# Turning the down projection's results of blocks 0 to 5 by VectorE squares and a trip through memory, with their dense product one step later

## The chip, the cores and the metric

The kernel runs on one core of a Trainium2 chip. The metric is the device time of one execution in microseconds (us); lower is better. Five engines work side by side: TensorE (PE in the rows; PEld is its weight load), VectorE (DVE), ScalarE (ACT), GpSimd (POOL) and SyncE (SP), whose queue issues nearly all transfers here.

## The reference, cut to what matters

1024 tokens (32 batches of 32) with 512 features go through a gated layer with adapters and then through a dense layer with masks:

```python
gate = lora_add(x @ W_gate.T, x, A_gate, B_gate)      # 512 -> 1376
up   = lora_add(x @ W_up.T, x, A_up, B_up)
act  = silu(gate) * up
down = lora_add(act @ W_down.T, act, A_down, B_down)  # 1376 -> 512
dots = softmax(down @ centroids.T / 0.1)              # 64 clusters
hits = dots > 0.01
query_sel, cluster_sel = any(hits, axis=1), any(hits, axis=0)
dense = down @ weight.T + bias                        # 512 -> 512
out  = x + where(query_sel[:, None] & cluster_sel[assignments][None, :], dense, 0)
```

Which adapter a batch uses is given by an index. `cluster_sel` needs the hits of all tokens, so the masks come last.

## The kernel before, in words

The tokens are eight blocks of 128. All large products are float32 split into a high and a low part, so each product is three matmuls: ScalarE makes the high part by a copy (`split_hi`, line 254), VectorE the low part by a subtraction (`split_lo`, line 257).

**Phase 1** (to about 155 us) makes gate and up in four pairs of blocks by three column thirds. VectorE turns the activations within 32 by 32 squares (line 697), SP writes them to memory (`turn_out`, line 318) and reads them back with the squares in their turned places (`turn_in`, line 331, eight reads for a third of two blocks).

**Phase 2** is `step(n, q)`, once for each block n from 0 to 7. In step n TensorE makes the down product of block n (lines 974 ff., chunks k = 0 to 10 of the 1376 inputs in `down`). Between them it runs the chain of block m = n - 1: `td_transpose(m)` (line 981) turns the adapter's small product; `lora_down(m)` (line 989) adds the adapter to the down result of block m; ScalarE copies that result from PSUM to `down_flat` (`copy_down`, line 565); `down_transpose(m)` (line 996) turns it, 128 by 128, four times, into bank 7; ScalarE and VectorE split what came out (`dnT_part_hi`, line 570, and `dnT_part_lo`, line 764); and `dense(m)` (line 1002) multiplies it by the dense weights and the centroids. The order of TensorE in step n is written by hand:

```python
down(n, q, 0, 4, first).then_inc(d_group, 1)
if chain: td_transpose(m)
down(n, q, 4, 6, first)
if chain: lora_down(m, qm)
down(n, q, 6, 8, first).then_inc(d_group, 1)
if chain: down_transpose(m)
down(n, q, 8, FC, first).then_inc(d_group, 1)
if chain and not last: dense(m)
```

Step n starts only when the down adapter of block n is split (`ad_lo`, n + 1 of them). The activations of block n + 1 are split during step n, in three groups (`at_group_hi`, `at_group_lo`); the third waits until step n has done its last chunk. VectorE ends its step with the evacuation of the dense results (`evacuate_first`, lines 769 and 771, `evacuate_second`, line 775) and opens the next with `td_chain` (lines 756 to 760), which `td_transpose` waits for.

All engines and queues keep the order in which their program is written. SP's order around the change is: the last two groups of turned reads (lines 375 to 382, with `load_xres(1)` and the four reads of `load_ad(1, 3)` between them), then `load_xres(2)`, and then for n = 3 to 6 `load_ad` (four reads, each with a register load ahead of it, line 285) and `load_xres(n)` (line 357, which waits until VectorE has split the third activation group of block n). On GpSimd's queue `bias_and_x` (line 431) adds bias to what `load_xres` brought.

After step 7 a tail (lines 1056 to 1095) does the dense product of blocks 6 and 7, the hits and the masks. VectorE's softmax runs in three parts (`SOFT`), the first for blocks 0 to 5, during step 7.

Of the kernel before, what the change touches and what calls it, by code (L numbers as in the profile page):

```python
# [31 lines left out]
P = 128  # L32
# [11 lines left out]
SQ = 32  # L44
# [12 lines left out]
B_HOME = [1, 0, 1]  # L57
SOFT = [(0, BLOCKS - 2), (BLOCKS - 2, BLOCKS - 1), (BLOCKS - 1, BLOCKS)]
WARM_UPS = 42
# [7 lines left out]
def build(nc, xT, x_tok, idx, idx_rows, wgu, wdT, ffnT, a_gu, a_dn, b_gu, b_dn, bias, assign, out):  # L67
    ctx = ExitStack()

    def sb(name, shape, dt=F32):  # L70
        return ctx.enter_context(nc.sbuf_tensor(name, shape, dt))

    def sem(name):
        return ctx.enter_context(nc.semaphore(name))
# [16 lines left out]
    t_T = sb("t_T", [P, 2, 2, P], F32R)  # L91
    ident = sb("ident", [P, P])
    turned = nc.dram_tensor("turned", [BLOCKS, P, FC * P], F32).ap()
    own_half = wd_raw[:, 0:2 * P].rearrange("p (g b t) -> p g b t", g=2, b=BPB)
# [29 lines left out]
    down_sb = x_raw[:, 0, :, :]  # L124
    down_flat = down_sb.rearrange("p c t -> p (c t)")
    td_masked = t_masked[:, 0, 0:RB].rearrange("p (b r) -> p b r", b=BPB)
    td_split = t_masked[:, 1, :].rearrange("p (s r) -> p s r", s=2)
# [3 lines left out]
    def scratch(n):  # L131
# [41 lines left out]
    ones_ready = sem("ones_ready")  # L173
    down_half = sem("down_half")
    onehot_ready, max_done, shifted, exp_done, sum_done, hits_ready, query_ready = (sem(n) for n in (
        "onehot_ready", "max_done", "shifted", "exp_done", "sum_done", "hits_ready", "query_ready"))
# [95 lines left out]
    def _(sp):  # L272
# [108 lines left out]
        load_ad(1, 3)  # L381
        turn_in(THIRDS * i + 2)
        load_xres(2)
        for n in range(3, BLOCKS - 1):
            sp.wait_ge(ad_lo, n)
            load_ad((n + 1) % 2, n + 1)
            load_xres(n)
        load_xres(BLOCKS - 1)
# [66 lines left out]
    def _(act):  # L455
# [101 lines left out]
        def copy_td_T(m):  # L557
            act.wait_ge(tdT_done, m + 1)
            act.activation(td_T, bank[7][:, 0:P], ACT.Copy).then_inc(tdT_copied, 1)  # L559

        def copy_down(m, qm, halves=(0, 1)):
            act.wait_ge(bd_done, m + 1)
            for half in halves:
                ps, hs = h_cols(qm, half)
                last = act.activation(down_flat[:, hs], bank[2 * qm + half][:, ps], ACT.Copy)
            last.then_inc(down_copied, 1)

        def dnT_part_hi(m):
            act.wait_ge(downT_done, m + 1)
            split_hi(act, dnT_split[:, 0, :], bank[7][:, :]).then_inc(dnT_hi, 1)  # L570
# [5 lines left out]

        def step(n, q, loads, thirds):
# [12 lines left out]
            at_group_hi(n + 1, 2)  # L590
# [19 lines left out]
        for k in range(1, 3):  # L610
            act.wait_ge(d_group, k + 1)
            at_group_hi(1, k)
        with act.Fori(0, PAIRS - 1) as i:
# [4 lines left out]
        copy_td_T(m)  # L618
        copy_down(m, 0)
        exp(0)  # L620
        dnT_part_hi(m)
        bd_part_hi(n, 1)

        copy_td_T(n)
        copy_down(n, 1, halves=(1,))
        for part in range(2):
            act.wait_ge(downT_done, n + 1 + part)
            split_hi(act, last_dnT[:, 0, last_half(part)], bank[LAST_T[part]][:, 0:H // 2]).then_inc(dnT_hi, 1)
        exp(1)
        exp(2)  # L630


# [10 lines left out]
    def _(dve):  # L643
# [110 lines left out]
        def td_chain(m, qm):  # L754
# [5 lines left out]
            dve.tensor_tensor(td_split[:, 1, :], td_masked.rearrange("p b r -> p (b r)"), td_split[:, 0, :], ALU.subtract).then_inc(td_ready, 1)  # L760

        def dnT_part_lo(m):
            dve.wait_ge(dnT_hi, m + 1)
            split_lo(dve, dnT_split[:, 1, :], bank[7][:, :], dnT_split[:, 0, :]).then_inc(dnT_lo, 1)
# [11 lines left out]

        def step(n, q):
# [50 lines left out]
        dve.wait_ge(consts, 9)  # L828
        with dve.Fori(0, PAIRS - 1) as i:
# [5 lines left out]
        dve.wait_ge(logits_out, m)  # L835
        soften(0, logits[:, 0:m, :])
        decide(0)
        ask(0)
        dnT_part_lo(m)
        bd_part_lo(n, 1)  # L840

# [5 lines left out]
        dve.wait_ge(logits_out, n)  # L847
        soften(1, logits[:, m:n, :])
# [4 lines left out]
        decide(1)  # L853
        ask(1)
        dve.wait_ge(last_logits, 1)
        soften(2, bank[LAST_LOGITS][:, 0:CLUSTERS].unsqueeze(1))
        evacuate_second(m)
        decide(2)
        ask(2)
        dve.wait_ge(count_done, 1)  # L860
        dve.tensor_scalar(cluster_sel[:, :], bank[COUNTS][0:CLUSTERS, 0:P], 0.0, None, ALU.is_gt).then_inc(sel_ready, 1)
# [11 lines left out]
    def _(pe):  # L873
# [142 lines left out]

        def step(n, q, chain=True, first=False, last=False):
# [43 lines left out]
        dense_part(0, 0, 3)  # L1061
        pe.wait_ge(hits_ready, 1)
        for k in range(m):
# [19 lines left out]
        for k in (m, n):  # L1083
            pe.wait_ge(hits_ready, 2 + k - m)
            counted = count_hits(k)
# [51 lines left out]
```

## Time and profile before

| | us |
|---|---|
| median of 3 runs | 270.83 (270.08 to 271.31) |
| the profiled execution, its own time | 270.43 |
| its span in the trace | 268.6 |
| TensorE busy | 257.4 (96% of the span) |
| VectorE busy | 132.5 (49%) |
| ScalarE busy | 96.9 (36%) |
| GpSimd busy | 50.2 (19%) |

Rows of the trace give a start and a duration in microseconds. The span is what the trace covers; the execution's time is 1.83 us longer. A row of the timeline that ends in x8 has merged eight instructions; a bracket tells how long the engine had been idle before and whom it waited for. Line numbers are those of the kernel before; lines 254 and 257 are helpers, so there the tiles tell which step it is.

### The profile page before, as it was taken

How to read it: one execution, taken by the hardware profiler on the slowest of the kernel's cores; microseconds unless marked ns; L12 is line 12 of the kernel's file. 1: busy time of each engine (PE TensorE's matmuls, PEld its weight loads, DVE VectorE, ACT ScalarE, POOL GpSimd, SP SyncE). 2: the span in 40 equal slices, each digit the busy share in tenths (PEclk: the TensorE clock that was granted, in tenths of full speed). 3: DMA queues.
4: the chain of work that ended last, by engine and by line, in shares of the span. 5: the costliest groups of instructions: out<-in, count | busy, mean ns of one | idle time of the engine just before them, and what ended most of it. 6: DMA issues, size and time to landing. Idle time of an engine off the chain costs nothing.

```text
span 268.6 us, 4746 instructions
## 1 busy us (share of the span) xinstructions
PE 257.4 (96%) x1639; PEld 231.4 (86%) x1639; DVE 132.5 (49%) x244; ACT 96.9 (36%) x176; POOL 50.2 (19%) x55
## 2 busy tenths in 40 slices
PE   7998999999999999999999999999999999999990
PEld 7686888878798877988788998999999999999970
DVE  2729537414237050561374983537552545264675
ACT  4765425111323030440435773515151524242343
POOL 3406104310053000232000423122212111111000
PEclk9999999999999999999999999999999999999998
DMA  6988745844769746298256365551403040111008
GB/s 177 312 286 279 254 137 163 244 139 111 224 187 301 211 148 184 96 257 240 71 144 208 132 204 170 140 140 40 133 0 132 0 132 9 70 37 44 0 2 312
DMA packets 39953, 40.77 MB, mean 152 GB/s; under 512 B 8290, under 2 KB 29794, under 8 KB 39938
## 3 DMA queue, kind: packets, MB, share of 16 engines
q1 hardware_dynamic: 37216, 32.33, 39.7%
q0 software_dynamic: 2432, 7.74, 9.4%
q10 hardware_dynamic: 290, 0.52, 0.6%
q8 instruction: 7, 0.11, 0.2%
q14 instruction: 8, 0.07, 0.1%
HBM read 32.71 MB, written 7.86 MB: 151 GB/s over the span
## 4 chain that ended last, share of the span: by engine, by line
PE 84%; SPq 5%; DVE 3%; DMA 3%; ACT 2%; issue 2%; ACTq 0%; DVEq 0%
PE bank L885 41%; PE bank L974 22%; PE bank L1002 9%; PE bank L902 6%; PE bank L879 3%; DMA act_T<-wgu 2%; PE bank L989 1%; SPq L284 1%; SPq L331 1%; SPq L285 1%; PE bank L996 1%; ACT bank L639 1%; DMA wd_raw<-assign 1%; DVE b_split L257 1%; DVE act_stage L693 0%
## 5 line engine op out<-in xcount | busy, mean ns | idle before, releaser
L885 PE MATMUL bank<-w_split,x_split 128*128 128x512 f32 (+1 forms) x576 | 123.0, 371 | 0.9 <-DVE w_split L257 0.6
L885 PEld LDWEIGHTS bank<-w_split,x_split 128*128 128x128 f32 x576 | 101.9, 188 | 19.7 <-issue 3.7
L974 PE MATMUL bank<-w_split,b_split 128*128 128x288 f32 (+1 forms) x336 | 49.1, 298 | 0.0
L974 PEld LDWEIGHTS bank<-w_split,b_split 128*128 128x128 f32 (+1 forms) x336 | 45.2, 188 | 0.0
L424 POOL DMA_INDIRECT b_raw<-b_gu,half_rows x24 | 25.4, 1057 | 94.6 <-DVE b_split L257 74.3
L693 DVE TENSOR_TENSOR act_stage<-act_stage,bank 128x512 f32<-128x512 f32 (+1 forms) x24 | 14.8, 641 | 51.6 <-PE bank L902 47.1
L491 ACT ACTIVATE act_stage<-bank 128x512 f32<-128x512 f32 (+1 forms) x24 | 13.0, 562 | 68.7 <-PE bank L902 62.5
L974 PE MATMUL bank<-w_split,at_first 128*128 128x288 f32 x192 | 26.8, 295 | 0.0
L974 PEld LDWEIGHTS bank<-w_split,at_first 128*128 128x128 f32 x192 | 25.8, 188 | 0.2 <-issue 0.2
L1002 PE MATMUL bank<-w_split,b_split 128*128 128x288 f32 x168 | 24.3, 297 | 0.0
L1002 PEld LDWEIGHTS bank<-w_split,b_split 128*128 128x128 f32 x168 | 22.8, 188 | 0.2 <-DVE b_split L257 0.2
L257 DVE TENSOR_TENSOR b_split<-act_T,b_split 128x512 fp32r<-128x512 f32 (+2 forms) x24 | 11.1, 489 | 18.1 <-ACT b_split L254 17.7
L902 PE MATMUL bank<-b_split,t_T 64*128 64x512 f32 (+1 forms) x144 | 18.2, 384 | 1.2 <-DVE b_split L257 1.2
L902 PEld LDWEIGHTS bank<-b_split,t_T 64*128 64x128 f32 x144 | 12.3, 184 | 6.3 <-issue 5.0
L559 ACT ACTIVATE t_T<-bank 128x128 fp32r<-128x128 f32 x8 | 2.2, 278 | 40.7 <-PE bank L981 40.7
L446 POOL DMA_INDIRECT b_raw<-b_dn,b_rows x8 | 8.4, 1052 | 42.0 <-DVE x_split L257 41.7
L257 DVE TENSOR_TENSOR b_split<-b_raw,b_split 128x1024 fp32r<-128x1024 f32 (+1 forms) x12 | 13.0, 1086 | 5.8 <-ACT b_split L254 5.8
L431 POOL TENSOR_TENSOR act_T<-wd_raw,act_T 128x512 f32<-128x512 f32 x8 | 10.4, 1301 | 28.0 <-DMA act_T<-x_tok 28.0
L254 ACT ACTIVATE b_split<-b_raw 128x1024 fp32r<-128x1024 f32 (+1 forms) x12 | 11.6, 969 | 10.6 <-DMA b_raw<-b_gu,half_rows 10.5
L257 DVE TENSOR_TENSOR w_split<-act_T,w_split 128x512 fp32r<-128x512 f32 (+2 forms) x16 | 13.3, 872 | 2.9 <-ACT w_split L254 2.8
L697 DVE STREAM_TRANSPOSE act_stage<-act_stage 128x512 f32<-128x512 f32 (+1 forms) x24 | 14.5, 643 | 0.0
L254 ACT ACTIVATE w_split<-act_T 128x512 fp32r<-128x512 f32 (+2 forms) x16 | 12.1, 775 | 6.2 <-DMA act_T<-wgu 5.9
(88 smaller groups left out, 200.6 us busy)
## 6 DMA issues: line engine op xcount, KB each, us to landing
turned<-act_stage SPq DMA_DIRECT2D x8, 512.0 KB, 3.0
act_T<-turned SPq DMA_DIRECT2D x64, 64.0 KB
wd_raw<-wdT SPq DMA_DIRECT2D x5, 512.0 KB, 4.6
x_raw<-xT SPq DMA_DIRECT2D x8, 256.0 KB, 3.1
a_raw<-a_gu SPq DMA_DIRECT2D x32, 64.0 KB, 2.3
act_T<-wgu SPq DMA_DIRECT2D x4, 512.0 KB, 5.4
act_T<-x_tok SPq DMA_DIRECT2D x8, 256.0 KB, 2.6
out<-act_T SPq DMA_DIRECT2D x8, 256.0 KB, 2.2
```

The source lines that it names most:

```text
L254: return eng.activation(dst, src, ACT.Copy)
L257: return eng.tensor_tensor(dst, src, hi.bitcast(F32), ALU.subtract)
L424: pool.indirect_dma_start(out=b_raw[:, B_HOME[j], u * w:(u + 1) * w], out_offset=None, in_=b_gu[j].rearrange("r (g n) -> (r g) n", g=2), i ...
L431: pool.tensor_tensor(act_T[:, m, 0:H], bias_rep, act_T[:, m, H:2 * H], ALU.add).then_inc(xb_ready, 1)
L446: pool.indirect_dma_start(out=bd_raw, out_offset=None, in_=b_dn, in_offset=bass.IndirectOffsetOnAxis(ap=b_rows[:, n:n + 1], axis=0)).then_ ...
L491: act.activation(stage_squares(j, u), acc_squares(j, 0, u), ACT.Silu).then_inc(silu_done, 1)
L693: dve.tensor_tensor(stage, stage, acc_squares(j, 1, u), ALU.mult).then_inc(act_done, 1)
L697: dve.transpose(flat, flat).then_inc(act_turned, 1)
L885: last = pe.matmul(acc(j, gu, u), x_part(u, xs, c), w_part(j, c, ws, gu), start=(c == 0 and (xs, ws) == (0, 0)), stop=False)
L902: last = pe.matmul(acc(j, gu, u), t_T[own, u, ts, :], b_split[own, v, bs, u * w:(u + 1) * w], start=False, stop=(bs == 1))
L974: last = pe.matmul(bank[2 * q + half][:, 0:HALF], at_part(as_, k, k + 1)[0:r, :], wd_split[0:r, k, ws, wd_cols(q, half)], start=(k == 0 an ...
L1002: last = pe.matmul(bank[4 + half][:, 0:cols], stationary[:, ds_, c * P:(c + 1) * P], ffn_split[:, c, ws, half * HALF:half * HALF + cols], ...
```

## The change

The four TensorE transposes of the down result stay for blocks 6 and 7 only. For blocks 0 to 5 VectorE turns `down_flat` within squares of 32 by 32 into `down_sq`, SP writes that to memory in one transfer and reads it back in four, into `down_flat` itself, and ScalarE and VectorE split it from there. The dense product of block m moves from the end of step m + 1 to the middle of step m + 2. `copy_down` of the next block waits until the turned block has been split, because both use `down_flat`. Steps 1 and 2 are written out ahead of the loops, and the softmax runs in four parts.

```diff
+    down_turned = nc.dram_tensor("down_turned", [BLOCKS, P, H], F32).ap()
+    down_sq = x_raw[:, 1, :, :].rearrange("p c t -> p (c t)")
...
+        def turn_down_out(m):
+            sp.wait_ge(down_sq_ready, m + 1)
+            sp.dma_start(down_turned[m], down_sq).then_inc(down_out, 16)
+        def turn_down_in(m):
+            sp.wait_ge(down_out, 16 * m + 16)
+            for k in range(BPB):
+                sp.dma_start(down_flat[k * SQ:(k + 1) * SQ, :].rearrange("r (i f) -> r i f", i=BPB),
+                             down_turned[m, :, k * P:(k + 1) * P].rearrange("(i r) f -> r i f", r=SQ)).then_inc(down_in, 16)
+        turn_down_out(0)
         load_xres(2)
-        for n in range(3, BLOCKS - 1):
-            sp.wait_ge(ad_lo, n)
-            load_ad((n + 1) % 2, n + 1)
-            load_xres(n)
+        turn_down_in(0)
+        for n in range(3, BLOCKS):
+            turn_down_out(n - 2)
+            if n < BLOCKS - 1:
+                sp.wait_ge(ad_lo, n)
+                load_ad((n + 1) % 2, n + 1)
+                load_xres(n)
+            turn_down_in(n - 2)
         load_xres(BLOCKS - 1)
...
+        def dnT_turned_hi(m):        # ScalarE
+            act.wait_ge(down_in, 16 * BPB * (m + 1))
+            split_hi(act, dnT_split[:, 0, :]..., down_flat...).then_inc(dnT_hi, 1)
         def copy_down(m, qm, halves=(0, 1)):
             act.wait_ge(bd_done, m + 1)
+            if not isinstance(m, int) or m:
+                act.wait_ge(dnT_lo, m)
...
             at_group_hi(n + 1, 0)
+            if turned_down:
+                dnT_turned_hi(m - 1)
             copy_down(m, qm)
             act.wait_ge(d_group, 3 * n + 2)
             at_group_hi(n + 1, 1)
-            dnT_part_hi(m)
...
+        def turn_down(m):            # VectorE
+            dve.wait_ge(down_copied, m + 1)
+            if not isinstance(m, int) or m:
+                dve.wait_ge(down_out, 16 * m)
+            dve.transpose(down_sq.rearrange("p (m k c) -> p m k c", m=BPB, k=HC),
+                          down_flat.rearrange("p (k m r) -> p m k r", k=HC, r=SQ)).then_inc(down_sq_ready, 1)
+        def dnT_turned_lo(m):
+            dve.wait_ge(dnT_hi, m + 1)
+            split_lo(dve, dnT_split[:, 1, :]..., down_flat..., dnT_split[:, 0, :]...).then_inc(dnT_lo, 1)
...
             td_chain(m, qm)
             at_group_lo(n + 1, 0)
+            if turned_down:
+                dnT_turned_lo(m - 1)
             at_group_lo(n + 1, 1)
-            dnT_part_lo(m)
+            turn_down(m)
             ad_part_lo(n + 1, qm)
             bd_part_lo(n, q)
             at_group_lo(n + 1, 2)
-            evacuate_first(m)
-            evacuate_second(m)
+            if turned_down:
+                evacuate_first(m - 1)
+                evacuate_second(m - 1)
...
             down(n, q, 6, 8, first).then_inc(d_group, 1)
-            if chain:
+            if last:
                 down_transpose(m)
+            if chain and dense_behind:
+                dense(m - 1)
             pe.wait_ge(at_lo, 3 * n + 3)
             down(n, q, 8, FC, first).then_inc(d_group, 1)
-            if chain and not last:
-                dense(m)
...
-        with pe.Fori(0, PAIRS - 1) as i:
+        step(1, 1, dense_behind=False)
+        step(2, 0)
+        with pe.Fori(1, PAIRS - 1) as i:
```

In the tail's lead (step 7) VectorE's order becomes: `td_chain(6)`, softmax of blocks 0 to 4, `dnT_turned_lo(5)`, its decision and query, `bd_part_lo(7)`, the evacuation of block 5, the start of block 5's softmax, `dnT_part_lo(6)`, its decision and query.

## Rows read from the trace of the kernel before

**Rows 1.** Page, part 1: busy us of TensorE and its share of the span.
```profile
PE 257.4 (96%) x1639; PEld 231.4 (86%) x1639; DVE 132.5 (49%) x244; ACT 96.9 (36%) x176; POOL 50.2 (19%) x55
```

**Rows 2.** Windows, step 3: length, busy us by engine, granted clock, DMA share, GB/s.
```profile
189.39:202.32 12.93, 12.93 (x101) 12.93 (x100) 6.77 (x13) 4.50 (x10) 2.37 (x2) 1.00 0.19 62
```

**Rows 3.** Chain of waits in order of time, step 3: start, us, what.
```profile
189.68 3.18 PE bank L974 x24
192.86 0.11 PE bank L981
192.97 1.58 PE bank L974 x12
194.56 0.48 PE bank L989 x4
195.04 1.58 PE bank L974 x12
196.62 0.44 PE bank L996 x4
197.06 2.37 PE bank L974 x18
199.43 3.19 PE bank L1002 x24
```

**Rows 4.** Timeline of steps 1 and 2: TensorE's loads, VectorE's adapter split, SP's queue.
```profile
170.71 2.41 PEld L974 LDWEIGHTS bank<-w_split,b_split 128*128 128x128 f32 x18
...
172.86 4.85 SPq L331 DMA_DIRECT2D act_T<-turned  x8
173.21 0.88 DVE L257 TENSOR_TENSOR w_split<-a_raw,w_split 128x704 fp32r<-128x704 f32 x1
...
177.81 0.38 SPq L357 DMA_DIRECT2D act_T<-x_tok  x1
```

**Rows 5.** Timeline of SP's queue alone, before step 1: start and issue time of transfers.
```profile
157.96 0.47 SPq L357 DMA_DIRECT2D act_T<-x_tok  x1
158.53 4.01 SPq L331 DMA_DIRECT2D act_T<-turned  x8
162.58 0.56 SPq L377 DMA_DIRECT2D wd_raw<-assign  x1
164.11 3.68 SPq L331 DMA_DIRECT2D act_T<-turned  x8
```

**Rows 6.** One line's transfers, `load_xres` (L357): time to landing over all eight.
```profile
DMA to landing us min/median/max: 2.6/2.6/4.2
```

**Rows 7.** Timeline of step 4: splits, the copy of the down result, SP's queue.
```profile
201.01 0.34 SPq L357 DMA_DIRECT2D act_T<-x_tok  x1
...
202.17 3.59 SPq L285 DMA_DIRECT2D a_raw<-a_dn  x4
...
206.14 0.63 ACT L254 ACTIVATE at_first<-act_T 128x512 fp32r x1
206.93 0.69 DVE L257 TENSOR_TENSOR at_first<-act_T,at_first 128x512 fp32r<-128x512 f32 x1 [3.09 <-ACT at_first L254]
...
208.01 0.66 ACT L565 ACTIVATE x_raw<-bank 128x224 f32<-128x224 f32 x2 [1.24 <-PE bank L989]
```

**Rows 8.** One line's instructions, VectorE's square transposes (L697): ns min/median/max.
```profile
L697 DVE STREAM_TRANSPOSE act_stage<-act_stage x24: 530/670/709, 27.2 to 155.9; 128x512 f32<-128x512 f32 x16, 128x384 f32<-128x384 f32 x8
```

**Rows 9.** Timeline, VectorE between steps 3 and 4: third split, evacuation, adapter chain.
```profile
200.32 0.62 DVE L257 TENSOR_TENSOR b_split<-act_T,b_split 128x256 fp32r<-128x256 f32 x2
...
202.76 0.46 DVE L775 TENSOR_TENSOR act_T<-act_T,bank 128x288 f32 x1 [1.02 <-PE bank L1002]
...
203.61 0.23 DVE L760 TENSOR_TENSOR t_masked<-t_masked 128x64 f32<-128x64 f32 x1
```

**Rows 10.** Timeline of step 2: GpSimd's addition and VectorE's split beside it.
```profile
180.97 1.29 POOL L431 TENSOR_TENSOR act_T<-wd_raw,act_T 128x512 f32<-128x512 f32 x1 [4.90 <-DMA act_T<-x_tok]
181.04 1.76 DVE L257 TENSOR_TENSOR at_first<-act_T,at_first 128x512 fp32r<-128x512 f32 x1 [3.04 <-ACT at_first L254]
```

More of the change, by code:

```diff
@@ L57 @@
 B_HOME = [1, 0, 1]
-SOFT = [(0, BLOCKS - 2), (BLOCKS - 2, BLOCKS - 1), (BLOCKS - 1, BLOCKS)]
+SOFT = [(0, BLOCKS - 3), (BLOCKS - 3, BLOCKS - 2), (BLOCKS - 2, BLOCKS - 1), (BLOCKS - 1, BLOCKS)]
 WARM_UPS = 42
@@ L174, in build @@
     down_half = sem("down_half")
+    down_sq_ready, down_out, down_in = sem("down_sq_ready"), sem("down_out"), sem("down_in")
     onehot_ready, max_done, shifted, exp_done, sum_done, hits_ready, query_ready = (sem(n) for n in (
@@ L559, in copy_td_T @@
             act.activation(td_T, bank[7][:, 0:P], ACT.Copy).then_inc(tdT_copied, 1)
+        def dnT_turned_hi(m):
+            act.wait_ge(down_in, 16 * BPB * (m + 1))
+            split_hi(act, dnT_split[:, 0, :].rearrange("p (k i c) -> p k i c", k=HC, i=BPB),
+                     down_flat.rearrange("p (i k c) -> p k i c", i=BPB, k=HC)).then_inc(dnT_hi, 1)
         def copy_down(m, qm, halves=(0, 1)):
             act.wait_ge(bd_done, m + 1)
+            if not isinstance(m, int) or m:
+                act.wait_ge(dnT_lo, m)
             for half in halves:
@@ L568, in dnT_part_hi @@
         def dnT_part_hi(m):
-            act.wait_ge(downT_done, m + 1)
+            act.wait_ge(downT_done, 1)
+            act.wait_ge(dense_done, 2 * m)
             split_hi(act, dnT_split[:, 0, :], bank[7][:, :]).then_inc(dnT_hi, 1)
@@ L575, in exp, with step @@
             act.activation(expd[:, n0:n1, :], expd[:, n0:n1, :], ACT.Exp, scale=1.0 / TEMPERATURE).then_inc(exp_done, 1)
-        def step(n, q, loads, thirds):
+        def step(n, q, loads, thirds, turned_down=True):
             m, qm = n - 1, 1 - q
@@ L612, in _ @@
             at_group_hi(1, k)
-        with act.Fori(0, PAIRS - 1) as i:
+        step(1, 1, 2, 2 * THIRDS, turned_down=False)
+        step(2, 0, 2, 2 * THIRDS)
+        with act.Fori(1, PAIRS - 1) as i:
             for q in (1, 0):
@@ L618, in _ @@
         copy_td_T(m)
+        dnT_turned_hi(m - 1)
+        exp(0)
         copy_down(m, 0)
-        exp(0)
+        bd_part_hi(n, 1)
         dnT_part_hi(m)
-        bd_part_hi(n, 1)
+        exp(1)
         copy_td_T(n)
@@ L626, in _ @@
         for part in range(2):
-            act.wait_ge(downT_done, n + 1 + part)
+            act.wait_ge(downT_done, 2 + part)
             split_hi(act, last_dnT[:, 0, last_half(part)], bank[LAST_T[part]][:, 0:H // 2]).then_inc(dnT_hi, 1)
-        exp(1)
         exp(2)
+        exp(3)
         act.wait_ge(rowmask_done, 1)
@@ L760, in td_chain @@
             dve.tensor_tensor(td_split[:, 1, :], td_masked.rearrange("p b r -> p (b r)"), td_split[:, 0, :], ALU.subtract).then_inc(td_ready, 1)
+        def turn_down(m):
[6 more added lines that the diff above has]
+            dve.wait_ge(dnT_hi, m + 1)
+            split_lo(dve, dnT_split[:, 1, :].rearrange("p (k i c) -> p k i c", k=HC, i=BPB),
+                     down_flat.rearrange("p (i k c) -> p k i c", i=BPB, k=HC),
+                     dnT_split[:, 0, :].rearrange("p (k i c) -> p k i c", k=HC, i=BPB)).then_inc(dnT_lo, 1)
         def dnT_part_lo(m):
@@ L775, in evacuate_second, with step @@
             dve.tensor_tensor(act_T[:, m, 0:HALF], act_T[:, m, 0:HALF], bank[4][:, 0:HALF], ALU.add).then_inc(dense_out, 1)
-        def step(n, q):
+        def step(n, q, turned_down=True):
             m, qm = n - 1, 1 - q
@@ L828, in _ @@
         dve.wait_ge(consts, 9)
-        with dve.Fori(0, PAIRS - 1) as i:
+        step(1, 1, turned_down=False)
+        step(2, 0)
+        with dve.Fori(1, PAIRS - 1) as i:
             for q in (1, 0):
@@ L834, in _ @@
         td_chain(m, 0)
-        dve.wait_ge(logits_out, m)
-        soften(0, logits[:, 0:m, :])
+        dve.wait_ge(logits_out, m - 1)
+        soften(0, logits[:, 0:m - 1, :])
+        dnT_turned_lo(m - 1)
         decide(0)
         ask(0)
+        bd_part_lo(n, 1)
+        evacuate_first(m - 1)
+        evacuate_second(m - 1)
+        dve.wait_ge(logits_out, m)
+        soften(1, logits[:, m - 1:m, :])
         dnT_part_lo(m)
-        bd_part_lo(n, 1)
+        decide(1)
+        ask(1)
         td_chain(n, 1)
@@ L847, in _ @@
         dve.wait_ge(logits_out, n)
-        soften(1, logits[:, m:n, :])
+        soften(2, logits[:, m:n, :])
         for part in range(2):
@@ L852, in _ @@
             split_lo(dve, last_dnT[:, 1, cols], bank[LAST_T[part]][:, 0:H // 2], last_dnT[:, 0, cols]).then_inc(dnT_lo, 1)
[L853 to L857, printed above, removed]
         decide(2)
         ask(2)
+        dve.wait_ge(last_logits, 1)
+        soften(3, bank[LAST_LOGITS][:, 0:CLUSTERS].unsqueeze(1))
+        evacuate_second(m)
+        decide(3)
+        ask(3)
         dve.wait_ge(count_done, 1)
@@ L1015, in count_hits, with step @@
             return pe.matmul(bank[COUNTS][0:CLUSTERS, 0:P], hits[:, n, :], ones[:, :], start=(n == 0), stop=(n == BLOCKS - 1))
-        def step(n, q, chain=True, first=False, last=False):
+        def step(n, q, chain=True, first=False, last=False, dense_behind=True):
             m, qm = n - 1, 1 - q
@@ L1049, in _ @@
         pe.wait_ge(act_done, 2 * STEPS)
-        with pe.Fori(0, PAIRS - 1) as i:
+        step(1, 1, dense_behind=False)
+        step(2, 0)
+        with pe.Fori(1, PAIRS - 1) as i:
             for q in (1, 0):
@@ L1061, in _ @@
         dense_part(0, 0, 3)
-        pe.wait_ge(hits_ready, 1)
+        pe.wait_ge(hits_ready, 2)
         for k in range(m):
@@ L1083, in _ @@
         for k in (m, n):
-            pe.wait_ge(hits_ready, 2 + k - m)
+            pe.wait_ge(hits_ready, 3 + k - m)
             counted = count_hits(k)
```

## The prediction

> **What bounds the kernel now.** The page comes first: TensorE is busy for 257.4 us of the span [rows 1]. The windows then show phase 2 by itself: in step 3 TensorE is busy for all 12.93 us, VectorE and ScalarE for about half or a third [rows 2]. The chain of waits confirms it: through steps 2 to 7 it runs on TensorE alone, and its pieces give the step's make-up [rows 3]. Chunks 0 to 3 take 3.18 us, the small transpose 0.11, chunks 4 and 5 1.58, the adapter 0.48, chunks 6 and 7 1.58, the four transposes of the down result 0.44, chunks 8 to 10 2.37 and the dense product 3.19. So a microsecond taken off TensorE here is a microsecond won, as long as nothing else ends later.
>
> **What is removed.** Six blocks lose their four transposes: 6 x 0.44 = 2.64 us of TensorE [rows 3]. A step of the new order needs 12.93 - 0.44 = 12.49 us of TensorE. That is all that there is to win; dense products are moved, not saved, and step 7, which had none, now has that of block 5. Nothing falls due to the split of the turned result: it costs VectorE and ScalarE what it did, and SP's and VectorE's new work is priced by whom it holds up.
>
> **The opening: block 0.** Step 1 has neither transposes nor a dense product now. Its last chunks' loads began at 170.71 and took 2.41 [rows 4]; 0.44 earlier they end at 172.68. Step 2 needs the adapter split that ends at 173.21 + 0.88 = 174.09 [rows 4]; the square transpose takes the place of a subtraction of about its length ahead of it, so step 2 begins some 1.4 us late. Without any wait TensorE would come to `dense(0)` 6.93 us (the first five pieces [rows 3]) after 172.68, at 179.6.
>
> When is `dense(0)` ready? VectorE has the squares by about 173.3, but SP is then issuing the eight reads of the last third, from 172.86 to 177.71, with `load_xres(2)` behind them at 177.81 [rows 4]. `turn_down_out(0)` stands between the two, so it is issued at 177.76. The diff does not touch what SP does before that. No row shows a write of this size. The nearest is `load_xres`, also 256 KB: 2.6 us to landing, 4.2 at most [rows 6]. I take 2.6, the median, as hardly anything is in flight beside it: 180.4. SP waits for it, then issues four reads. Eight of that form take 3.68 to 4.85 us, so one each 0.5 us [rows 4, 5]. The eight that began at 158.53 had been issued by 162.54, the last at about 162.1; SP, which waits for them, went on at 164.11, so a read lands about 2.0 us after its issue [rows 5]. The four begin at 180.4, 180.9, 181.4 and 181.9, and the last lands at 183.9. ScalarE's high part takes 0.63, the gap to VectorE 0.16 (206.14 + 0.63 to 206.93), the low part 0.69 [rows 7]; with 0.1 of wake-ups that is 1.6, and `dense(0)` starts at 185.5. TensorE idles 185.5 - 179.6 = 5.9 us in all, the 1.4 at step 2's start among them. Bounds: a write that lands in 2.0 gives 5.3, one in 4.2 gives 7.5.
>
> **Blocks 1 to 4: a loop through SP.** `copy_down` of block m waits until block m - 1, read back into the same tile, is split. That closes a loop, from one landing to the next. From landing to squares: high part, gap and low part 1.6; `copy_down` 0.66; behind it ScalarE's second activation group 0.63, the gap 0.16 and VectorE's subtraction 0.69, which stand ahead of `turn_down` on their engines (same shapes as [rows 7]); the square transpose 0.67 [rows 8]. Less about 0.1 of overlap this is 4.3 us. From squares to landing: the write is issued in 0.4; then SP does the four adapter reads of `load_ad`, from the end of `load_xres` at 201.35 to 205.76, 4.4 us with the register loads [rows 7]; `load_xres` 0.4; and four reads, the last 1.5 after the first, with 2.0 to land. The write lands beside `load_ad`, so it adds nothing. That is 8.7. One round takes 13.0 us against 12.49 of TensorE, so SP's list sets the pace, and each of the four rounds from `dense(0)` to `dense(4)` adds 0.5: 2.0 us. Bounds: nothing, if the round falls under 12.49, as TensorE then sets the pace; and 1.7 a round if the last read lands as late as the slowest `load_xres`, 4.2 instead of 2.0 and partly overlapped with it.
>
> **The rest.** At a step's end VectorE now has the third split, the evacuation and the adapter chain in a row. The split ended at 200.94, 1.5 after the last chunk (199.43 [rows 3]); one copy of up to 0.46 and then 202.76 to 203.84, 1.1, end 3.1 after it [rows 9], and TensorE wants the chain's result after 3.18 [rows 3]: nothing to 0.3 us, hidden in the loop except in step 7, where I put 0.2. Block 5's reads have no `load_ad` ahead of them and come in time: squares 4.3 after the landing, then about 6 to the next, while `dense(5)` is due some 14 later. For the tail `dnT_part_lo(6)` must follow `dense(5)`, an evacuation (0.46) and a short softmax start within the 2.37 us of chunks 8 to 10; I cost it at nothing, and if that cover is gone up to 0.5.
>
> **The sum.** +5.9 + 2.0 + 0.2 - 2.64 = +5.5 us. The profiled execution took 270.43 (span 268.6 and 1.83 around it), 0.4 below the median of 270.83; on the median the forecast is 276.3.
>
> **Where a rule speaks against the change.** A VectorE subtraction that begins 0.07 us after GpSimd's addition takes 1.76 us [rows 10] where the same shape takes 0.69 [rows 7], and ends after the addition does. The low part of the turned result is such a subtraction now: its input lay in PSUM before. The Trainium skill, "SBUF — State Buffer", section "Who interferes with whom", states that a VectorE instruction with two SBUF inputs waits for a GpSimd instruction that reads SBUF, and one with a single SBUF input does not; the trace agrees [rows 10]. In the new order `load_xres` goes out just ahead of the four reads, and GpSimd adds as soon as it lands. With 2.6 to landing the addition covers 2.8 to 4.1 us after its issue, and the subtraction starts at about 4.8 (last read issued at 1.9, landed 3.9, high part 0.63): no meeting. With 4.2, the value of the one at 157.96 with reads right behind it [rows 5, 6], it covers 4.4 to 5.7, and they meet.
>
> **Rivals.** (a) *The addition in the way*: if they meet, the low part ends up to 1.07 later (1.76 - 0.69) in each round, and it is in the loop: 4 x 1.0 = +4, 280.3. For it speaks the order of the issues, against it that the shortest and the median landing are both 2.6 [rows 6]. (b) *The opening alone*: if the round trip fits in 12.49, because reads land in 1.5 or SP goes through `load_ad` faster, the steps run at TensorE's pace: 5.9 + 0.2 - 2.64 = +3.5, 274.3. The margin is only 0.5. (c) *Faster*: the trips are all hidden and only the transposes go: 268.2. This decides at `dense(0)`: it would have to be ready by about 181, 4.5 us ahead of my working, which needs the write to leave while SP still issues the reads of the last third. Each later step has slack enough on paper, VectorE and ScalarE being half idle; SP's queue [rows 4] speaks against the first. That the change does not do what it says I leave out: four transposes in each of steps 1 to 7 make 28, and the code keeps those of step 7.
>
> **Chances.** My working, near 276.3: 0.53; (a) 0.2; (b) 0.21; (c) 0.04; no change, an opening half hidden, 0.02. Half a per cent, 1.35 us, is about what can be told from no change here. So slower 0.94, same 0.02, faster 0.04. The range takes in (b) with the shorter opening, 5.3 - 2.64 = +2.7, and (a) with some of the longer one, +10: 273.4 to 281.
>
> **What would show it.** L996 only in step 7, 4 times. TensorE idle for about 4.4 us ahead of the first dense product, released by the low part's subtraction, at about 181 to 185.5; 1.4 before it at step 2's start. SP's write of block 0 directly behind the last L331. From there a distance of some 13.0 us from one dense product's start to the next, with an idle of 0.3 to 0.6 ahead of each, on SP's order of write, four adapter reads, `load_xres`, four reads. For (a): a subtraction of over 1 us into `b_split` from `x_raw` beside L431. For (b): 12.5 between dense products and no wait on them. A first dense product near 180 would make the forecast wrong at once, as would a fall of the granted clock, 1.00 through step 3 [rows 2], in the long idle.

## The result, and the profile after

The changed kernel took 278.01 us (median of 4, 277.50 to 279.24) against 270.67 for the kernel before in the same session (4 runs): a ratio of 1.0277, 95% interval 1.0252 to 1.0302. It is slower, as forecast, by 7.3 us and not by 5.5. Two later sessions ran it again, unaltered, at 277.29 and 277.38 us. The profiled execution took 279.24, with a span of 277.5.

In the profile after, old line numbers read as follows: L974 is L1031 (down chunks), L981 is L1038 (small transpose), L996 is L1053 (the four transposes), L1002 is L1059 (dense), L331 is L334, L357 is L360, L285 is L288 with its register load, L254 is L257 (ScalarE's high parts), L257 is L260 (VectorE's low parts), L431 is L450. In the kernels of the experiments lines move by a few more; the tiles tell which step a row is. New are L389 (the write of the squares), L394 (the four reads) and L798 (the square transpose).

The page's first part answers to [rows 1]: TensorE is busy for longer although 24 matmuls are gone.

```profile
PE 259.9 (94%) x1615; PEld 232.2 (84%) x1615; DVE 135.4 (49%) x255; ACT 97.1 (35%) x177; POOL 50.3 (18%) x55
```

The timeline after, from step 2 on (start, duration, engine, line; in brackets the idle time ahead and its releaser):

```profile
174.33 0.70 DVE L798 STREAM_TRANSPOSE x_raw<-x_raw 128x512 f32<-128x512 f32 x1
174.63 4.32 SPq L334 DMA_DIRECT2D act_T<-turned  x8
175.85 3.48 PE L1031 MATMUL bank<-w_split,at_first 128*128 128x288 f32 x24 [1.41 <-DVE w_split L260]
178.99 0.43 SPq L389 DMA_DIRECT2D down_turned<-x_raw  x1
181.54 1.75 SPq L394 DMA_DIRECT2D x_raw<-down_turned  x4
184.89 0.63 ACT L257 ACTIVATE b_split<-x_raw 128x512 fp32r<-128x512 f32 x1 [4.62 <-DMA x_raw<-down_turned]
185.55 0.69 DVE L260 TENSOR_TENSOR b_split<-x_raw,b_split 128x512 fp32r<-128x512 f32 x1 [4.56 <-ACT b_split L257]
186.30 6.13 PE L1059 MATMUL bank<-w_split,b_split 128*128 128x288 f32 x24 [3.20 <-DVE b_split L260]
188.88 0.34 SPq L389 DMA_DIRECT2D down_turned<-x_raw  x1
190.07 3.64 SPq L288 DMA_DIRECT2D a_raw<-a_dn  x4
196.21 0.34 SPq L360 DMA_DIRECT2D act_T<-x_tok  x1
196.60 1.85 SPq L394 DMA_DIRECT2D x_raw<-down_turned  x4
...
217.63 0.34 SPq L389 DMA_DIRECT2D down_turned<-x_raw  x1
218.78 3.63 SPq L288 DMA_DIRECT2D a_raw<-a_dn  x4
222.51 0.37 SPq L360 DMA_DIRECT2D act_T<-x_tok  x1
222.93 1.85 SPq L394 DMA_DIRECT2D x_raw<-down_turned  x4
227.86 3.44 PE L1059 MATMUL bank<-w_split,b_split 128*128 128x288 f32 x24 [0.16 <-DVE b_split L260]
...
241.18 3.46 PE L1059 MATMUL bank<-w_split,b_split 128*128 128x288 f32 x24 [0.53 <-DVE b_split L260]
...
251.16 1.30 POOL L450 TENSOR_TENSOR act_T<-wd_raw,act_T 128x512 f32<-128x512 f32 x1 [4.69 <-DMA act_T<-x_tok]
251.21 1.80 DVE L260 TENSOR_TENSOR b_split<-x_raw,b_split 128x512 fp32r<-128x512 f32 x1 [0.34 <-ACT b_split L257]
```

Read the opening first. VectorE has the squares at 175.03, but SP issues the last third's eight reads until 178.95, and only then the write. SP goes on with the reads 2.55 us after the write's issue began. TensorE waits 1.41 us at step 2's start and 3.20 ahead of `dense(0)`. Then a later round: the write at 217.63, the four adapter reads, `load_xres`, the four reads from 222.93, and the dense product at 227.86, behind an idle of 0.16. Its rows stand as the prediction listed them. The first round differs in one place: `load_xres`, which follows the adapter reads within 0.1 us in the later round, comes only at 196.21, 2.5 us after their end at 193.71.

TensorE's waits in steps 1 to 7 (what waited, for whom; total us, times, longest) are few:

```profile
PE bank L1059 <- DVE b_split L260: 4.1, 4, 3.2
PE bank L1031 <- DVE w_split L260: 1.4, 1, 1.4
PE bank L1038 <- DVE t_masked L792: 0.9, 1, 0.9
```

What is to be found is 279.24 - 270.43 = 8.8 us and the 2.64 saved, 11.4 in all. The first two of these rows, the waits that the change made, come to 5.5. The windows around `dense(0)` show what else there is (length, busy us of PE, PEld, DVE, ACT and POOL, then the granted clock, DMA share, GB/s):

```profile
183.00:184.00 1.00, 0.10 (x1) 0.00 (x0) 0.00 (x0) 0.00 (x0) 0.86 (x1) 1.00 0.54 147
184.00:185.00 1.00, 0.00 (x0) 0.00 (x0) 0.00 (x0) 0.11 (x1) 0.41 (x1) 1.00 0.25 74
185.00:186.00 1.00, 0.00 (x0) 0.00 (x0) 0.45 (x1) 0.52 (x1) 0.00 (x0) 0.76 0.00 0
186.00:188.00 2.00, 1.70 (x7) 1.70 (x8) 0.70 (x2) 1.66 (x4) 0.00 (x0) 0.50 0.00 0
...
190.00:192.00 2.00, 2.00 (x11) 2.00 (x10) 0.23 (x1) 0.00 (x0) 0.96 (x1) 0.50 0.39 125
192.00:193.00 1.00, 1.00 (x8) 1.00 (x8) 0.00 (x0) 0.00 (x0) 0.00 (x0) 0.83 0.79 139
...
186.30:201.65 15.35, 15.35 (x96) 15.24 (x96) 7.01 (x14) 4.53 (x10) 2.24 (x2) 0.80 0.32 93
```

TensorE stopped at 183.10. In the window from 185 the granted clock is 0.76, and from 186 to 192 it is 0.50, the lower level of 1.2 GHz. The dense product that begins at 186.30 takes 6.13 us, where later ones take 3.44. So the page's longer busy time is slower work, not more of it. The starts of the dense products are 186.30, 201.65, 214.92, 227.86 and 241.18: rounds of 15.35, 13.27, 12.94 and 13.32, together 54.88. The last window is the first round: TensorE is busy for all of it, so it is the slow work that makes it long. The slow work holds up SP too: `load_xres` waits for the third activation group, which waits for the last chunks of step 2.

This execution also lost 1.5 us in phase 1, which the change does not touch: the clock's mean is 0.83 from 5 to 15 us, and the first small transpose (L1038) starts at 168.06 where the kernel before has it at 166.56. In the repeat at 277.29 it starts at 166.47 with no such fall, so I take terms from the repeats too.

### The profile page after: what moved, and what is told of

The parts are those of the page before. It is cut to its first block, busy times and chain, and to the rows that moved or that the text cites. A ratio compares the mean times of both kernels' runs of the same rounds, so it can differ in the third digit from the quotient of the medians.

```text
span 277.5 us, 4704 instructions
## 1 busy us (share of the span) xinstructions
PE 259.9 (94%) x1615; PEld 232.2 (84%) x1615; DVE 135.4 (49%) x255; ACT 97.1 (35%) x177; POOL 50.3 (18%) x55
## 4 chain that ended last, share of the span: by engine, by line
PE 71%; SPq 11%; DMA 7%; issue 3%; DVE 3%; ACT 3%; ACTq 0%; DVEq 0%
PE bank L942 43%; PE bank L1031 9%; PE bank L1059 8%; PE bank L959 6%; SPq L334 4%; DMA x_raw<-down_turned 3%; PE bank L936 3%; SPq L287 2%; SPq L394 2%; SPq L288 2%; DMA act_T<-wgu 2%; DVE b_split L260 2%; ACT b_split L257 2%; ACT bank L671 1%; DMA down_turned<-x_raw 1%
## 5 line engine op out<-in xcount | busy, mean ns | idle before, releaser
L942 PE MATMUL bank<-w_split,x_split 128*128 128x512 f32 (+1 forms) x576 | 124.3, 374 | 1.3 <-DVE w_split L260 0.9
L1031 PE MATMUL bank<-w_split,b_split 128*128 128x288 f32 (+1 forms) x336 | 48.5, 297 | 0.0
L1031 PEld LDWEIGHTS bank<-w_split,b_split 128*128 128x128 f32 (+1 forms) x336 | 45.6, 189 | 0.0
L1059 PE MATMUL bank<-w_split,b_split 128*128 128x288 f32 x168 | 27.4, 321 | 4.1 <-DVE b_split L260 4.1
L1059 PEld LDWEIGHTS bank<-w_split,b_split 128*128 128x128 f32 x168 | 25.3, 208 | 5.1 <-DVE b_split L260 5.0
L1031 PE MATMUL bank<-w_split,at_first 128*128 128x288 f32 x192 | 27.0, 297 | 1.4 <-DVE w_split L260 1.4
L1031 PEld LDWEIGHTS bank<-w_split,at_first 128*128 128x128 f32 x192 | 25.9, 189 | 1.9 <-DVE w_split L260 1.6
L260 DVE TENSOR_TENSOR b_split<-act_T,b_split 128x512 fp32r<-128x512 f32 (+2 forms) x24 | 11.7, 513 | 27.6 <-ACT b_split L257 27.5
L450 POOL TENSOR_TENSOR act_T<-wd_raw,act_T 128x512 f32<-128x512 f32 x8 | 10.9, 1361 | 46.9 <-DMA act_T<-x_tok 34.5
L257 ACT ACTIVATE b_split<-act_T 128x512 fp32r<-128x512 f32 (+5 forms) x24 | 10.0, 447 | 22.8 <-PE bank L1031 22.8
L257 ACT ACTIVATE w_split<-act_T 128x512 fp32r<-128x512 f32 (+2 forms) x16 | 12.1, 774 | 7.0 <-DMA act_T<-wgu 6.9
L260 DVE TENSOR_TENSOR w_split<-act_T,w_split 128x512 fp32r<-128x512 f32 (+2 forms) x16 | 13.4, 872 | 2.2 <-ACT w_split L257 2.2
L257 ACT ACTIVATE b_split<-b_raw 128x1024 fp32r<-128x1024 f32 (+1 forms) x12 | 11.6, 966 | 7.5 <-DMA b_raw<-b_gu,half_rows 7.5
L260 DVE TENSOR_TENSOR b_split<-b_raw,b_split 128x1024 fp32r<-128x1024 f32 (+1 forms) x12 | 13.0, 1085 | 2.0 <-ACT b_split L257 2.0
L465 POOL DMA_INDIRECT b_raw<-b_dn,b_rows x8 | 7.7, 960 | 30.8 <-DVE x_split L260 30.5
```

The lines of the kernel that those rows point to most:

```text
L257: return eng.activation(dst, src, ACT.Copy)
L260: return eng.tensor_tensor(dst, src, hi.bitcast(F32), ALU.subtract)
L450: pool.tensor_tensor(act_T[:, m, 0:H], bias_rep, act_T[:, m, H:2 * H], ALU.add).then_inc(xb_ready, 1)
L942: last = pe.matmul(acc(j, gu, u), x_part(u, xs, c), w_part(j, c, ws, gu), start=(c == 0 and (xs, ws) == (0, 0)), stop=False)
L1031: last = pe.matmul(bank[2 * q + half][:, 0:HALF], at_part(as_, k, k + 1)[0:r, :], wd_split[0:r, k, ws, wd_cols(q, half)], start=(k == 0 an ...
L1059: last = pe.matmul(bank[4 + half][:, 0:cols], stationary[:, ds_, c * P:(c + 1) * P], ffn_split[:, c, ws, half * HALF:half * HALF + cols], ...
```

## The experiments

**The changed kernel again** (two repeats, no edit).

> The changed kernel once more, unaltered. In its first profile TensorE ran at the lower clock in two places: from about 8.5 to 11.2 us, before anything that the change touches, and from 185.5 to 192.4 us, after the wait ahead of the first dense product. Theory A (the second fall belongs to the change, the first does not): the second is there again, the first may not be; then step 1's small transpose begins near 166.6 and not 168.1 us, and the span is near 276. Theory B (both falls are chance): neither is there, and the span is near 273.

> The changed kernel beside e_warm2b on one chip, so that the price of the half-speed stretch in the changed kernel can be told from chance. Theory B (formed after e_warm2: the stretch makes the first round 2 us longer, but the loop through SP gives part of that back in the later rounds): 277 to 278 us, within 0.7 us of e_warm2b. Theory A (it is paid in full): 2 us above e_warm2b.

Measured: 277.29 us (ratio 1.0244, 1.0169 to 1.0319) and 277.38 (1.0242, 1.0206 to 1.0277). `dense(0)` starts at 184.79 and 185.65; rounds 15.12, 13.11, 13.14, 13.26, and 14.20, 13.17, 13.31, 13.29. The fall of the clock in the opening belongs to the changed kernel, as both show it again; the early one does not.

**Block 0's trip ahead of the last third's reads.**

```diff
         load_ad(1, 3)
-        turn_in(THIRDS * i + 2)
...
         turn_down_out(0)
-        load_xres(2)
         turn_down_in(0)
+        load_xres(2)
+        turn_in(THIRDS * i + 2)
```

> SP writes and reads back block 0 ahead of the eight reads of the last third and of load_xres(2), not behind them. Theory A (the opening wait comes from SP's queue): the write is issued at about 175 instead of 179 us, the first dense product is ready about 4 us earlier, TensorE waits under 0.5 us for it instead of 3.3, the clock stays at 1.00, and the time falls by 5 to 5.5 us to about 272.7. Rival (VectorE and ScalarE are late in step 2, or the trip itself is long): the first dense product gains 1 us at most, and the time stays above 276.

Measured: 272.06 us (1.0055, 1.0027 to 1.0084), 5.2 below the changed kernel. SP's part of the timeline, and `dense(0)`:

```profile
173.31 0.33 SPq L388 DMA_DIRECT2D down_turned<-x_raw  x1
175.34 2.13 SPq L393 DMA_DIRECT2D x_raw<-down_turned  x4
177.57 0.44 SPq L360 DMA_DIRECT2D act_T<-x_tok  x1
178.10 3.71 SPq L334 DMA_DIRECT2D act_T<-turned  x8
181.19 3.35 PE L1059 MATMUL bank<-w_split,b_split 128*128 128x288 f32 x24
```

The write leaves 4.3 us earlier than in the repeat of the same session (177.60), TensorE no longer waits at `dense(0)`, and the clock stays at 1.00. Counted from the first small transpose, `dense(0)` comes 3.6 us earlier than in that repeat (14.69 against 18.32), and the first round is 2.4 shorter. What remains are the wait of 1.2 at step 2 and rounds of 12.76, 13.23, 13.16 and 13.40. So the opening is the order of SP's queue, and the loop is a cost of its own.

**The reads ahead of the adapter loads, in the loop.**

```diff
             turn_down_out(n - 2)
+            turn_down_in(n - 2)
             if n < BLOCKS - 1:
                 ...
                 load_xres(n)
-            turn_down_in(n - 2)
```

> In SP's order for n = 3 to 7 the four reads of the turned block stand directly behind its write, ahead of the four adapter reads and of load_xres. The opening is left as it is. Theory A (SP's list between write and reads sets the pace of steps 3 to 6): rounds two to four take 12.5 to 12.8 us instead of 12.9 to 13.3, the first stays at 15.3 as it is TensorE at half speed, and the time falls by about 1.5 us to 276.5. Rival (the chain of split, copy, split, squares on ScalarE and VectorE sets the pace, or GpSimd's addition in its way): rounds two to four stay at 13 or above.

Measured: 276.17 us (1.0202, 1.0155 to 1.0248), with rounds of 14.13, 12.83, 12.55 and 12.53. Its timeline, one round of SP's, two dense products, and step 7:

```profile
184.91 4.96 PE L1059 MATMUL bank<-w_split,b_split 128*128 128x288 f32 x24 [3.67 <-DVE b_split L260]
187.50 0.34 SPq L389 DMA_DIRECT2D down_turned<-x_raw  x1
189.54 1.73 SPq L394 DMA_DIRECT2D x_raw<-down_turned  x4
192.09 3.66 SPq L288 DMA_DIRECT2D a_raw<-a_dn  x4
...
199.04 3.35 PE L1059 MATMUL bank<-w_split,b_split 128*128 128x288 f32 x24
...
247.78 1.28 POOL L450 TENSOR_TENSOR act_T<-wd_raw,act_T 128x512 f32<-128x512 f32 x1 [4.70 <-DMA act_T<-x_tok]
247.85 1.77 DVE L260 TENSOR_TENSOR b_split<-x_raw,b_split 128x512 fp32r<-128x512 f32 x1 [1.32 <-ACT b_split L257]
...
250.42 0.66 PE L1053 MATMUL bank<-ident,x_raw 128*128 128x128 f32 x4 [0.78 <-ACT x_raw L591]
```

No dense product but the first has a wait any more, and the last rounds are within 0.06 us of TensorE's 12.49: SP's list between write and reads was the loop's bound. New is a wait of 0.78 in step 7: VectorE's subtraction, 0.07 us behind GpSimd's addition, takes 1.77 us, `copy_down` waits for it, and the transposes for that.

**Both orders together**, and **the clock held up**. The first kernel makes both edits above. The others add products that nobody reads, ahead of `dense(0)` in step 2, so that TensorE works while it waits: 26 of them, then 56 (in two sessions), then 56 with the loop's edit.

```diff
+            for _ in range(fill):
+                pe.matmul(bank[6][:, 0:P], ones[:, :], ones[:, :], start=True, stop=True)
             if chain and dense_behind:
                 dense(m - 1)
...
-        step(2, 0)
+        step(2, 0, fill=56)
```

> 26 small products of ones into a bank that is otherwise unused stand in step 2 between chunk 7 and the first dense product, so that TensorE is busy through most of its wait. Nothing else is altered, and the wait still ends when the turned block is split. Theory A (the clock fell because of that wait, and the half-speed stretch is paid): granted clock 1.00 from 184 to 194, the 24 products of the first dense product in 3.4 us instead of 6.1, the first round (start of one dense product to the next) 13.1 instead of 15.3, time about 275.8, 2.2 under the changed kernel. Rival (the loop through SP sets the pace whatever TensorE does in step 2, so the half-speed stretch is hidden): no more than 0.3 us gained.

Measured, with 26 products: 277.47 us (1.0246, 1.0206 to 1.0285). The 26 products took only 1.62 us, TensorE then idled 2.3, and the clock fell all the same; this run told nothing on the clock's price.

> As e_warm, but with 56 products of ones instead of 26, since those took 1.6 us and left 2.3 us idle, and the clock fell all the same. 56 take about 3.5 us, nearly the whole wait. Theory A (the half-speed stretch comes from the idle wait and is paid): clock 1.00 from 182 to 194, the first dense product in 3.4 us, dense product to dense product 13.1 to 13.4 us from the first on, time about 275.2, some 2 us under the changed kernel (277.3 to 278.0). Rival (the loop through SP hides the half-speed stretch, as e_warm's first round of 15.6 us with a wait of 1.3 us suggests): clock at 1.00, but the second dense product starts where it did, and the time stays within 0.5 us of the changed kernel's.

> The kernel of e_warm2 once more, beside c_same2 on one chip. Theory B: clock 1.00, first round about 13.2 us, yet 277 to 278 us, since a read of a turned block lands late (3.5 instead of 2.0 us) in one round or another and TensorE waits for it each time. Theory A: 275.3.

Measured, with 56 products: 277.6 (1.0273, 1.0228 to 1.0317) and 277.79 us (1.0265, 1.0233 to 1.0296). The timeline of TensorE in the second:

```profile
181.22 3.30 PE L1089 MATMUL bank<-ones 128*128 128x128 bf16 x56
185.12 3.44 PE L1059 MATMUL bank<-w_split,b_split 128*128 128x288 f32 x24 [0.59 <-DVE b_split L260]
198.19 3.45 PE L1059 MATMUL bank<-w_split,b_split 128*128 128x288 f32 x24 [0.32 <-DVE b_split L260]
212.50 3.45 PE L1059 MATMUL bank<-w_split,b_split 128*128 128x288 f32 x24 [1.24 <-DVE b_split L260]
```

The clock is 1.00 throughout and the first round falls from 14.20 in the unaltered kernel of that session to 13.07, but the second rises to 14.31, where the reads of block 2 land late. The four rounds take 54.00 against 53.97. So the simple account, half speed adds its 2 us and these come off with it, fell: in this order of SP's queue, the kernel with added products was no faster. It is not a clean test, though. All three profiles with added products in this order have one read of block 1 or 2 that landed late, 3.2 to 3.6 us after its issue; in the three profiles of the unaltered kernel the last read of blocks 1 to 4 took 2.0 to 2.5 (the last section tells what stood beside the late ones).

> The 56 products of ones in step 2 and e_loop's order of SP's queue together. In e_loop TensorE sets the pace of rounds two to four, so nothing behind the half-speed stretch can take it back. Theory B (the price of the stretch is hidden only where SP's loop sets the pace): the first round falls from 14.3 to 12.6 us, and the time lies 1.5 to 2 us under e_loop's 276.2, near 274.5. Rival (the stretch has no price of its own): 276.

Measured, with 56 products and the loop's order: 273.08 us (1.0090, 1.0066 to 1.0115), 3.1 below the loop's edit alone, rounds 12.59, 12.82, 12.53 and 12.54. Once TensorE and not SP sets the pace, the half-speed stretch is paid: 14.13 less 12.59 is 1.5 us. Another 1.0 is step 7, where the addition came behind the subtraction this time: from `dense(4)` to `dense(5)` are 12.87 us instead of 13.88, so not all of the 3.1 is the clock's. The rest, 0.6, can't be read from the profile: the profiled execution, at 275.35, was the longest of seven, and its first small transpose starts at 167.77 where the loop's edit alone has 166.50.

> Both alterations of SP's queue together: block 0 ahead of the last third's reads, and in each later step the reads of the turned block directly behind its write. Theory A (the loss lies in SP's order alone, at these two places): 272.1 of e_first less four rounds of about 0.6, 269.6; dense products 12.5 to 12.7 us apart; what is left of waits on TensorE is 1.1 us at step 2's start, some 0.6 us ahead of the small transposes and up to 0.8 in step 7. Rival (something else binds once SP is out of the way, VectorE above all): rounds of 13 us and 271.5 or more.

Measured, with both orders of SP and no added products: 269.86 us (0.9968, 0.9947 to 0.9989), rounds of 12.54, 12.82, 12.55 and 12.55. The opening still loses 1.9 us (`dense(0)` at 181.53 where the prediction's working without a wait has 179.6), which with the 2.64 saved leaves about the 0.7 measured.

**The later dense product without the trip.** TensorE turns every block again, behind `dense`; the dense product stays one step later and the softmax in four parts.

```diff
-        turn_down_out(0)
         load_xres(2)
-        turn_down_in(0)
...
             bd_part_hi(n, q)
+            dnT_part_hi(m)
...
             if chain and dense_behind:
                 dense(m - 1)
+            if chain and not last:
+                down_transpose(m)
```

> The later dense product alone: its place in the middle of the next step, the four softmax parts and the evacuation order are those of the changed kernel, but all down results are turned by TensorE, behind the dense product of the step, and nothing of them goes through memory. Theory A (the loss is the trip through memory, and moving the dense product costs next to nothing): TensorE's work is that of the kernel before; with up to 0.3 us a step ahead of the small transposes and up to 1 us at step 2's start the time is 270.6 to 272.5. Rival (the new order itself is what costs): 275 or more.

Measured: 270.85 us (1.0015, 0.9995 to 1.0035), rounds 12.96, 13.28, 12.99 and 13.01. TensorE waited twice in steps 1 to 6:

```profile
PE bank L1027 <- DVE t_masked L784: 0.9, 1, 0.9
PE bank L1020 <- DVE w_split L260: 0.2, 1, 0.2
```

The move by itself costs nothing that can be told here. The loss belongs to the trip and to what stands in its way.

**Everything that delays block 0's trip moved.** On top of both SP orders, step 1 makes block 0's squares and splits the adapter ahead of the second activation group, the evacuation goes behind the next step's adapter chain, and SP's last `load_xres` waits for block 5's low part, so that addition and subtraction do not meet in step 7.

```diff
         for n in range(3, BLOCKS):
...
+        sp.wait_ge(dnT_lo, BLOCKS - 2)
         load_xres(BLOCKS - 1)
...
             td_chain(m, qm)
+            if evacuate:
+                evacuate_first(m - 2)
+                evacuate_second(m - 2)
...
+            if not turned_down:
+                turn_down(m)
+                ad_part_lo(n + 1, qm)
             at_group_lo(n + 1, 1)
```

> e_first_loop and three more waits taken away: in step 1 ScalarE and VectorE split the adapter ahead of the second activation group; VectorE evacuates a dense result behind the next adapter chain, not ahead of it; SP holds back the last load_xres until block 5 is split, so that GpSimd's addition doesn't meet that split. Theory A (TensorE is the bound when no queue is late, and the transposes are 2.64 us): TensorE without waits from step 2 to the tail, time 268.0 (270.6 - 2.64), ratio to before 0.990. Rival (the moved work costs VectorE or ScalarE as much as TensorE saves): 270 or more.

Measured: 269.5 us (0.9962, 0.9938 to 0.9986); the 268.0 was missed. Rounds are 12.50 to 12.59, but TensorE waits 1.2 at `dense(0)`: the write, issued at 173.96, let SP go on only 3.3 us later.

The last kernel moves `load_ad(1, 3)` behind that trip too.

```diff
-        sp.wait_ge(ad_lo, 2)
-        load_ad(1, 3)
...
         turn_down_out(0)
         turn_down_in(0)
+        sp.wait_ge(ad_lo, 2)
+        load_ad(1, 3)
         load_xres(2)
         turn_in(THIRDS * i + 2)
```

> e_all with one more move in SP's queue: the adapter reads of block 3 stand behind the write and the reads of block 0, not ahead of them, as they held that write back by some 2 us and TensorE waited 1.2 us for the first dense product. Theory A: no wait ahead of any dense product, 268.4 us (269.5 less 1.2), ratio to before 0.992. Rival (the write then meets other traffic, or the wait moves to the adapter split of step 3): 269.5.

Measured: 267.64 us (0.9885, 0.9859 to 0.9910), faster than both kernels. Its timeline, SP in the opening and the first two dense products:

```profile
170.40 0.34 SPq L386 DMA_DIRECT2D down_turned<-x_raw  x1
172.45 2.91 SPq L391 DMA_DIRECT2D x_raw<-down_turned  x4
176.19 3.68 SPq L288 DMA_DIRECT2D b_raw<-a_dn  x4
179.70 3.35 PE L1069 MATMUL bank<-w_split,b_split 128*128 128x288 f32 x24
...
192.20 3.35 PE L1069 MATMUL bank<-w_split,b_split 128*128 128x288 f32 x24
```

The write leaves 7.6 us ahead of its place in that session's repeat (178.01), the reads are back before `dense(0)` is due, and no dense product waits: the rounds are 12.50, 12.52, 12.51 and 12.52.

## Why the prediction was right or wrong

**The opening, +5.9: held, some 0.6 less.** Without waits, `dense(0)` follows the first small transpose by 0.11 + 6.01 + 6.93 (that transpose, the rest of step 1, then the five pieces of [rows 3]). It came 5.2 us later than that in the profile after and 5.3 in both repeats. The pieces stand too: SP waited 2.55 us from the write's issue (2.6 taken), and high and low part with their gaps took 1.4 from 184.89 to `dense(0)` (1.6 taken). That the write stands behind the last third's reads was the main cause: moving it took off 3.6 of the 5.3, and the 1.6 that stayed are mostly the wait at step 2's start (1.2). The time fell by 5.2 because the clock stayed up as well.

**The rounds, +2.0: this is the mis-sized term.** The place and the mechanism held: SP's list between write and reads sets the pace, and with the reads ahead of `load_ad` the rounds fall to TensorE's 12.5. But the four rounds take 54.88, 54.63 and 53.97 us in three profiles of the same kernel, against 4 x 12.49 = 49.96: +4.0 to +4.9 where I put 2.0. The step that failed is "one round takes 13.0 us", applied to all four. Rounds 2 to 4 measure 12.9 to 13.3, mean 13.2, so 0.2 each is missing there: the reads take 2.2 to 2.4 us to land at the median, where 2.0 was taken. The first round measures 14.2 to 15.35 and is most of the miss. I had named a fall of the clock in the long idle as what would make the forecast wrong, and given it no price. It fell, and TensorE worked through the whole of that round, at 0.50 until 192 in the profile after. In SP's list the step that failed is `load_xres`, put at 0.4 us: it waited 2.4, 2.1 and 1.2 us longer than in a later round of the three profiles, and less that the first round is 13.0 each time. With the clock held up it was 13.07, 1.1 shorter than in the same session's repeat. That the kernel with added products gained nothing in all is due to its next round, longer by the same 1.1, with the late read; what delays that read is not shown.

**Step 7, +0.2, and the tail: held.** From `dense(4)` to the next dense product are 13.05 us, against 12.49 + 0.44. In the tail `dense(6)` begins 5.64 us after `dense(5)`, against 3.19 + 2.37 = 5.56 for the work between: `dnT_part_lo(6)` is in time.

**The transposes, -2.64: held,** as the last kernel shows: 3.0 us under the kernel before, at rounds of 12.5. The interval, 0.9859 to 0.9910 of 270.64, leaves 2.4 to 3.8, which holds the 2.64. From the first small transpose to the end of the span its profile takes 99.4 us, against 102.0 in the kernel before: 2.7 less.

**The sum.** For the first repeat: 5.3 + 4.7 + 0.1 - 2.64 = +7.5, and its profiled execution, 277.36, is 6.9 above the 270.43 of the one before. Part of the miss is hidden by luck: the opening was put 0.6 too high, the rounds 2.0 to 2.9 too low.

**The rivals.** (a) The addition in the way: it met the subtraction only in step 7 (1.80 us instead of 0.69), not in rounds 1 to 4, and in the two repeats the subtraction came first and took 0.69; it cost nothing in the changed kernel, and with the loop's edit 0.78. The Trainium skill, "SBUF — State Buffer", section "Who interferes with whom", has a VectorE instruction with two SBUF inputs contend with a GpSimd instruction that reads SBUF; the trace agrees, as the subtraction, begun 0.05 us behind, ends 0.55 us after the addition does. (b) The opening alone: refuted, as the rounds are 12.9 to 15.35 and not 12.5. (c) Faster: refuted for the change as made, but my condition for it, `dense(0)` ready by about 181, is what the last kernel meets, and its 268.2 is near the 267.64 measured. Most of the difference was an order of SP's queue that I took as given: the two edits to it alone lead to 269.86. For the rest, block 0's squares and adapter split, the evacuation and the last `load_xres` were moved, and `load_ad(1, 3)` went behind the trip.

## What to carry to other kernels

Work that is moved from a busy engine to a trip through memory costs what the issuing queue does between the two halves of the trip: put the write and its reads next to each other there, ahead of everything that is due later, and count SP's list as an engine. A wait on an engine that was never idle is more than its length: price the work behind it at the lower clock too, and ask which queue waits for that slower work. When such a change loses, try the order of the queue before giving it up; here the same idea went from 7 us slower to 3 us faster by reordering alone, on SP's queue for the most part and in three places on VectorE and ScalarE.

## What the runs showed of the hardware that was not expected

The granted clock fell from 1.00 while TensorE had been idle for about 2.4 us (183.10 to some 185.5), and was back at 1.00 by 193, after TensorE had worked from 186.30 on. In the second repeat it fell at about 185.9, after TensorE had idled for 3.48 us and gone to work again at 185.65. In the profile before, the one fall of phase 2 is in the window from 266 (0.63), some 5 us after the last matmul's end at 261.3. With 26 added products the fall came in the window from 185 (0.83) although TensorE had gone to work again at 184.49:

```profile
184.00:185.00 1.00, 0.51 (x4) 0.51 (x5) 0.43 (x1) 0.47 (x2) 0.00 (x0) 1.00 0.00 0
185.00:186.00 1.00, 1.00 (x9) 1.00 (x8) 0.26 (x1) 1.00 (x3) 0.00 (x0) 0.83 0.00 0
186.00:188.00 2.00, 2.00 (x10) 2.00 (x9) 2.00 (x4) 0.91 (x2) 0.00 (x0) 0.50 0.04 13
```

The four reads of 64 KB do not land at one distance: 1.9, 2.4 and 3.3 us (least, median, most) in the changed kernel, 1.8, 2.0 and 4.5 in the fastest.

What stood beside the late reads of the kernels with added products is a packet of 16 KB on the queue that the profile calls "instruction". The first row is from 208.5 to 209 us in the kernel with 56 products, where the last read of block 2 took 3.2 us; the second is from 207 to 211 in the unaltered repeat of that session, where the same read took 2.0 and only an 8 KB packet passed.

```profile
q8 instruction: 1, 0.02, 14.6%
...
q14 instruction: 1, 0.01, 0.7%
```

The other two late reads have a 16 KB packet beside them too, from 196.1 and 209.2; in the three profiles of the unaltered kernel such a packet begins only as the reads of a block have landed, or later. In the kernel that missed its 268.0 one began at 174.2, beside the write that took 3.3 us; most writes of that size took 2.0. Against it, one at 191.8 in the first experiment delayed nothing, and with the loop's order one read took 3.6 us with no such packet, beside the adapter reads. So it fits, but no run here was made to show it.
